# Fewer VectorE operations with two SBUF inputs in an attention and mixture-of-experts kernel, and a later turn of the row maxima

**Trace summary.** One profiled execution on the slowest core, in us unless ns is written; L12 is line 12 of the kernel. 1 busy time (PEld: TensorE's weight loads), 2 busy tenths in 40 slices (PEclk: granted clock), 3 DMA queues, 4 the chain that ended last, 5 costly groups with the idle time before them and its releaser, 6 DMA issues.

```text
span 1110.3 us, 25910 instructions
## 1 busy us (share of the span) xinstructions
PE 891.0 (80%) x9035; PEld 656.2 (59%) x9035; DVE 738.2 (66%) x2612; ACT 664.4 (60%) x1267; POOL 610.3 (55%) x518
## 2 busy tenths in 40 slices
PE   5668999899899999999999989874766757666626
PEld 2346777677677767767767767764444535555412
DVE  3557978998998998998998999981622212222206
ACT  4466887787788788787878878660202222222304
POOL 6033334367547557557637636746326756666655
PEclk9888999999999999999999999996867978877758
DMA  5565577554334434333443424004023433333237
GB/s 145 167 201 176 155 207 195 144 133 106 81 87 104 109 76 112 99 87 95 105 96 88 113 62 113 31 4 143 31 76 109 119 90 115 110 96 104 62 128 276
DMA packets 100466, 126.21 MB, mean 114 GB/s; under 512 B 18708, under 2 KB 61163, under 8 KB 99313
## 3 DMA queue, kind: packets, MB, share of 16 engines
q1 hardware_dynamic: 91120, 107.70, 35.2%
q0 software_dynamic: 9216, 16.86, 4.8%
HBM read 33.96 MB, written 42.24 MB: 69 GB/s over the span
## 4 chain that ended last, share of the span: by engine, by line
PE 41%; DVE 19%; another core or an unknown queue 11%; issue 10%; ACT 8%; SPq 5%; DMA 5%; DVEq 0%; POOL 0%; ACTq 0%; POOLq 0%
PE PS L1074 5%; PE PS L927 4%; SPq L1730 4%; PE PS L896 4%; DVE JUNK L1299 4%; PE PS L950 3%; PE PS L953 3%; DMA Q<-QL 2%; PE PS L916 2%; PE PS L971 2%; ACT PH L1166 2%; PE PS L972 2%; DVE PL L1324 2%; PE PS L973 2%
## 5 line engine op out<-in xcount | busy, mean ns | idle before, releaser
L1623 POOL TENSOR_TENSOR PL<-PF,PH 128x1024 f16<-128x1024 f32 x128 | 275.9, 2155 | 321.1 <-ACT PH L1166 306.8
L1299 DVE CUSTOM_DVE_ANT_0 JUNK<-PS,M 128x512 f16<-128x512 f32 (+3 forms) x512 | 237.5, 485 | 56.9 <-PE PS L927 55.6
L1160 ACT ACTIVATE PF<-PS 128x512 f32<-128x512 f32 (+1 forms) x384 | 187.7, 527 | 64.5 <-PE PS L953 58.0
L1656 POOL DMA_INDIRECT y_rows<-BIG,Q x160 | 155.8, 973 | 104.0 <-ACT BIG L1213 60.9
L1166 ACT ACTIVATE PH<-PF 128x1280 f16<-128x1280 f32 x128 | 161.9, 1265 | 0.0
L927 PE MATMUL PS<-K,Q 128*128 128x512 f16 (+3 forms) x512 | 132.5, 304 | 32.2 <-DMA Q<-QL 21.5
L950 PE MATMUL PS<-Q,K 128*128 128x512 f16 (+3 forms) x512 | 151.6, 304 | 5.0 <-ACT PF L1160 4.8
L1647 POOL DMA_INDIRECT xe_rows<-PAY,DEST x128 | 128.2, 1002 | 44.4 <-issue 30.9
L953 PE MATMUL PS<-Q,K 128*128 128x512 f16 (+3 forms) x512 | 148.8, 303 | 0.0
L971 PE MATMUL PS<-VH,PH 128*128 128x65 f16 x1280 | 139.0, 196 | 9.3 <-DVE Y L1347 8.7
L972 PE MATMUL PS<-VL,PH 128*128 128x64 f16 x1280 | 139.1, 195 | 0.0
(11 more groups left out here) (220 smaller groups left out, 2067.7 us busy)
## 6 DMA issues: line engine op xcount, KB each, us to landing
K<-KH SPq DMA_DIRECT2D x128, 128.0 KB, 2.3
Q<-QH SPq DMA_DIRECT2D x128, 128.0 KB, 2.4
xe_rows<-PAY SPq DMA_DIRECT2D x20, 520.0 KB, 3.8
Q<-xe_rows SPq DMA_DIRECT2D x32, 325.0 KB
K<-KL SPq DMA_DIRECT2D x64, 128.0 KB, 2.3
Q<-QL SPq DMA_DIRECT2D x64, 128.0 KB, 2.6
y_rows<-PAY SPq DMA_DIRECT2D x16, 512.0 KB, 4.8
K<-in_L_ffn_w_dram SPq DMA_DIRECT2D x96, 64.0 KB
```

The source lines that it names most:

```text
L1160: e.activation(PF[:, n % PBUF, c0:c0 + width], PS[:, k, 0:width], ACT.Exp).then_inc(s["c_exp"], 1)
L1299: e.tensor_tensor_reduce(JUNK[:, n_ttr % 2, 0:width], PS[:, 2 + k, c0:c0 + width], M0[:, 512 - width:512], 1.0, -3e38, ALU.add, ALU.max, M ...
L1623: e.tensor_tensor(PL[:, n % PBUF, PSPLIT:1280], PF[:, n % PBUF, PSPLIT:1280], PH[:, n % PBUF, PSPLIT:1280], ALU.subtract).then_inc(s["c_lp ...
L1656: e.indirect_dma_start(out=y4[:, :], out_offset=bass.IndirectOffsetOnAxis(ap=XE[:, x_ % 6, k, 128:129].bitcast(I32), axis=0), in_=OUT[:, x ...
```

**Old kernel.**

| | before |
|---|---|
| time, median of 3 (lowest to highest) | 1112.2 us (1111.62 to 1117.31) |
| the profiled execution: time, span | 1112.37 us, 1110.3 us |
| mean granted TensorE clock | 0.906 |
| busy: TensorE (PE) | 891.0 us (80%) |
| busy: VectorE (DVE) | 738.2 us (66%) |
| busy: ScalarE (ACT) | 664.4 us (60%) |
| busy: GpSimd (POOL) | 610.3 us (55%) |

**Reference program.**

```python
def _L0_attn_ref(x, Wq, Wk, Wv, Wo, null_k, null_v, logit_scale):   # H = 16 heads, D = 64
    q, k, v = ((x @ W).reshape(Bx, Tx, H, D).transpose(0, 2, 1, 3) for W in (Wq, Wk, Wv))
    k = jnp.concatenate([k, jnp.broadcast_to(null_k, (Bx, H, 1, D))], axis=2)
    v = jnp.concatenate([v, jnp.broadcast_to(null_v, (Bx, H, 1, D))], axis=2)
    scale = jnp.exp(logit_scale).reshape(1, H, 1, 1) / jnp.sqrt(jnp.asarray(D, x.dtype))
    att = jnp.einsum('bhtd,bhsd->bhts', q, k) * scale
    att = jnp.where(causal, att, jnp.finfo(att.dtype).min)      # the null key is always open
    w = jax.nn.softmax(att, axis=-1)
    y = jnp.einsum('bhts,bhsd->bhtd', w, v)
    return y.transpose(0, 2, 1, 3).reshape(Bx, Tx, H * D) @ Wo

def _L0_ffn_ref(x, wg, w1, w2, w3, sw1, sw2, sw3):
    w, idx = _gate(xf, wg)     # softmax over 32 experts, the best 4 of 8 groups, the best 4 experts
    # each expert takes at most cap = 640 rows: scattered by place, run through
    # silu(x w1) * (x w3) @ w2, weighted, and added back to the tokens
    z = jax.nn.silu(xf @ sw1) * (xf @ sw3) @ sw2
    return (y + z).reshape(shape)

x = L0_attn_x                                # (8, 512, 128) float32
x = _layernorm(x + _L0_attn_ref(...), axis=-1)
x = _layernorm(x + _L0_ffn_ref(...), axis=-1)
```

**Modification.**

- The low part `PL` of every head is made whole by GpSimd; VectorE's share of 256 columns is gone.
- The null score is no longer joined to the maxima by an operation of its own, but is the initial value of the reductions (except in unit 0, where it isn't ready in time).
- The null differences (`NMD`) and the shares of the null value (`R`) are made by GpSimd. A new step, `shares`, stands at the head of `unit_out`.
- The first layer norm is applied by ScalarE as a scale and a bias; GpSimd works out the bias (`SH1`) with two more small operations.
- The turn of the maxima stands `NGP` = 9 places behind their negation, 4 before; the null differences are placed after it, and their exponential 3 places behind them.

```diff
--- before.py
+++ after.py
@@ -29,14 +29,13 @@
 
 LM = 7
 PBUF = 3
-PSPLIT = 256
 SCAT = 2
 NUL = -9
 FR = 1024
 F0 = -5
 F1 = 1.0
 HOLD = 4
-NGP = 4
+NGP = 9
 NH = 16 * NB
 
 ORDER = (("copy v",), ("take y",), ("take y",), ("scores", 0), ("max", 0), ("take y",), ("place",),
@@ -92,8 +91,8 @@
     steps, marks = [], {}
     c = {name: count(name) for name in (
         "c_x", "c_pm", "c_am", "c_dm", "c_st", "c_mx", "c_pj", "c_pv", "c_exp", "c_hc", "c_aj", "c_ttr",
-        "c_lc", "c_lp", "c_dj", "c_dv", "c_dr", "c_y", "c_mrow", "c_xr", "c_pg", "c_xts", "c_sc", "c_fill", "c_ph",
-        "c_pz", "c_as", "c_dz")}
+        "c_lp", "c_dj", "c_dv", "c_dr", "c_y", "c_mrow", "c_xr", "c_pg", "c_xts", "c_sc", "c_fill", "c_ph",
+        "c_pz", "c_as", "c_dz", "c_nm", "c_sh", "c_na")}
     c |= {f"c_k{i}": count(f"c_k{i}") for i in range(4)} | {f"c_q{i}": count(f"c_q{i}") for i in range(4)}
 
     def step(*what):
@@ -233,14 +232,13 @@
         mx_free[k] = (("mx", n, part),)
 
     def row_max(u):
-        step("max all", u)
-        mark("mfin", u, by="c_dr")
-        yield
+        if u == 0:
+            step("max all", u)
+            mark("mfin", u, by="c_dr")
+            yield
         step("max negate", u)
         mark("ng", u, by="c_dr")
         yield
-        step("max null", u)
-        mark("nm", u, by="c_dr")
         yield from pause(NGP)
         yield from take()
         step("max turn", u, free)
@@ -251,6 +249,9 @@
         release(("mrow", u))
         mark("mdma", u, by="c_mrow", n=64)
         yield
+        step("max null", u)
+        mark("nm", u, by="c_nm")
+        yield from pause(3)
         step("null exp", u)
         mark("pn", u, by="c_aj")
         yield
@@ -272,7 +273,6 @@
 
     def low_p(n):
         step("low p", n)
-        mark("lc", n, by="c_lc")
         mark("lp", n, by="c_lp")
 
     def values(n, qs):
@@ -299,6 +299,8 @@
 
     def unit_out(u):
         b, g = divmod(u, 4)
+        step("shares", u)
+        mark("sh", u, by="c_sh")
         for pp in range(2):
             yield from take()
             step("y turn", u, pp, free)
@@ -345,7 +347,7 @@
         step("deviation", b)
         mark("rs", b, by="c_pg")
         yield from pause(12)
-        dv("normalize")
+        dv("normalize", by="c_na")
         yield from pause(6)
         yield from take()
         step("x1 turn", b, free)
@@ -664,7 +666,6 @@
     ONES = sb("ONES", [128, 128], BF16)
     NS = sb("NS", [128, 2, 4, 16], F32)
     MXV = sb("MXV", [128, 2, 4, 4], F32)
-    MM = sb("MM", [128, 2, 4, 4], F32)
     NG16 = sb("NG16", [128, 2, 80], F16)
     NMD = sb("NMD", [128, 2, 4, 4], F32)
     PN = sb("PN", [128, 3, 4, 4], F32)
@@ -676,6 +677,8 @@
     MV = sb("MV", [128, 4, 2], F32)
     VE = sb("VE", [128, 4], F32)
     RS = sb("RS", [128, 4], F32)
+    NME = sb("NME", [128, 4], F32)
+    SH1 = sb("SH1", [128, 4], F32)
     MHALF = sb("MHALF", [128, 4], F32)
     IO8 = sb("IO8", [128, 8, 4], F32)
     IO32 = sb("IO32", [128, 4, 32], F32)
@@ -735,7 +738,7 @@
     s_wh, s_wl = sem("s_wh"), sem("s_wl")
     l_wk, l_wq, l_ls, l_nc, l_wv, l_wo, l_wg, l_sw = (
         sem(n) for n in ("l_wk", "l_wq", "l_ls", "l_nc", "l_wv", "l_wo", "l_wg", "l_sw"))
-    s_ve0 = sem("s_ve0")
+    s_ve0, s_rs0 = sem("s_ve0"), sem("s_rs0")
 
     HIGH = {"k": 1, "q": 2, "v": 3}
 
@@ -958,7 +961,6 @@
                 u, j = divmod(n, 4)
                 h, vs = 2 * (j // 2) + j % 2, u % 2
                 w.wait_ge(*at("hc", n))
-                w.wait_ge(*at("lc", n))
                 w.wait_ge(*at("lp", n))
                 for half in range(2):
                     w.wait_ge(*at("vh", u, half))
@@ -981,7 +983,7 @@
                 i.then_inc(s["c_pm"], 1)
             elif name == "r turn":
                 b, free = a
-                w.wait_ge(*at("y", 16 * b + 15))
+                w.wait_ge(*at("sh", 4 * b + 3))
                 bank_free(free)
                 for q in range(4):
                     i = e.transpose(MISC[0:80, q * 128:(q + 1) * 128], R[:, b % 2, 16 * q:16 * q + 80], IDF[:, :])
@@ -1149,13 +1151,13 @@
                 u, = a
                 w.wait_ge(*at("nm", u))
                 w.wait_ge(*at("y", 4 * (u - 3) + 3))
+                w.wait_ge(*at("sh", u - 3))
                 e.activation(PN[:, u % 3, :, :], NMD[:, u % 2, :, :], ACT.Exp).then_inc(s["c_aj"], 1)
             elif name == "scores":
                 n, seg, k, _ = a
                 c0, width, _ = SEGS[seg]
                 w.wait_ge(*at("st", n, seg))
                 w.wait_ge(*at("hc", n - PBUF))
-                w.wait_ge(*at("lc", n - PBUF))
                 w.wait_ge(*at("lp", n - PBUF))
                 e.activation(PF[:, n % PBUF, c0:c0 + width], PS[:, k, 0:width], ACT.Exp).then_inc(s["c_exp"], 1)
             elif name == "high p":
@@ -1174,6 +1176,18 @@
                 w.wait_ge(*at("rT", b))
                 w.wait_ge(*at("wo", 4 * b - 1))
                 e.activation(RT[0:16, :], MISC[0:16, :], ACT.Copy).then_inc(s["c_am"], 1)
+            elif name == "normalize":
+                b, = a
+                w.wait_ge(*at("rs", b))
+                w.wait_ge(s_wl, 3)
+                w.wait_ge(s_wh, 3)
+                w.wait_ge(*at("uh", 0))
+                w.wait_ge(*at("ul", 0))
+                w.wait_ge(*at("wgt", 0))
+                for q in range(4):
+                    i = e.activation(X1[:, 4 * b + q, :], XA[:, b % 2, q, :], ACT.Identity, bias=SH1[:, q:q + 1],
+                                     scale=RS[:, q:q + 1])
+                i.then_inc(s["c_na"], 1)
             elif name == "x1 copy":
                 b, = a
                 w.wait_ge(*at("xT1", b))
@@ -1292,37 +1306,30 @@
                 ab, pp = j % 2, j // 2
                 w.wait_ge(*at("mx_pe", n, part))
                 w.wait_ge(s_const, 1)
-                w.wait_ge(*at("mfin", u - 2))
+                w.wait_ge(*at("ng", u - 2))
+                if u:
+                    w.wait_ge(*at("ns", u // 4))
+                null = 4 * (u % 4) + 2 * pp + ab
                 for q, c0 in MAX_TILES[part]:
                     width = 128 * (q + 1)
                     w.wait_ge(s["c_ttr"], n_ttr - 1)
                     e.tensor_tensor_reduce(JUNK[:, n_ttr % 2, 0:width], PS[:, 2 + k, c0:c0 + width], M0[:, 512 - width:512],
-                                           1.0, -3e38, ALU.add, ALU.max,
+                                           1.0, NS[:, u // 4 % 2, q, null:null + 1] if u else -3e38, ALU.add, ALU.max,
                                            MXV[:, u % 2, q, 2 * ab + pp:2 * ab + pp + 1]).then_inc(s["c_ttr"], 1)
                     n_ttr += 1
             elif name == "max all":
                 u, = a
                 w.wait_ge(*at("mx", 4 * u + 3, 2))
                 w.wait_ge(*at("ns", u // 4))
-                e.tensor_tensor(four(MM, u), four(MXV, u), null_of(u), ALU.max).then_inc(s["c_dr"], 1)
+                e.tensor_tensor(four(MXV, u), four(MXV, u), null_of(u), ALU.max).then_inc(s["c_dr"], 1)
             elif name == "max negate":
                 u, = a
-                w.wait_ge(*at("mfin", u))
+                w.wait_ge(*at("mx", 4 * u + 3, 2))
+                if u == 0:
+                    w.wait_ge(*at("mfin", u))
                 w.wait_ge(*at("mT", u - 2))
-                e.tensor_scalar(negated(u), MM[:, u % 2, :, :], -1.0, None, ALU.mult).then_inc(s["c_dr"], 1)
-            elif name == "max null":
-                u, = a
-                w.wait_ge(*at("ng", u))
-                w.wait_ge(*at("pn", u - 2))
-                e.tensor_tensor(four(NMD, u), negated(u).rearrange("p q (ab pp) -> p q ab pp", ab=2), null_of(u), ALU.add).then_inc(s["c_dr"], 1)
-            elif name == "low p":
-                n, = a
-                for seg in range(3):
-                    w.wait_ge(*at("exp", n, seg))
-                w.wait_ge(*at("hc", n))
-                w.wait_ge(*at("pv", n - PBUF))
-                e.tensor_tensor(PL[:, n % PBUF, 0:PSPLIT], PF[:, n % PBUF, 0:PSPLIT], PH[:, n % PBUF, 0:PSPLIT],
-                                ALU.subtract).then_inc(s["c_lc"], 1)
+                w.wait_ge(*at("nm", u - 2))
+                e.tensor_scalar(negated(u), MXV[:, u % 2, :, :], -1.0, None, ALU.mult).then_inc(s["c_dr"], 1)
             elif name == "take y 0":
                 n, = a
                 u, j = divmod(n, 4)
@@ -1335,6 +1342,7 @@
                 n, = a
                 w.wait_ge(*at("y0", n))
                 w.wait_ge(*at("y", n - 2))
+                w.wait_ge(*at("sh", n // 4 - 2))
                 e.reciprocal(RD[:, n // 4 % 2, n % 4, :], D4[:, n % 2, :]).then_inc(s["c_y"], 1)
             elif name == "take y 2":
                 n, = a
@@ -1346,10 +1354,6 @@
                 w.wait_ge(*at("rT", b - 2))
                 i = e.tensor_tensor(Y[:, u % 2, :, h * 64:(h + 1) * 64], acc[:, :, 0:64],
                                     RD[:, u % 2, j, :].unsqueeze(2).broadcast_to((128, 4, 64)), ALU.mult)
-                if j == 3:
```

(40 more changed lines are left out.)

**Effect.** New time over old: 1.0281, so slower.

The change makes the kernel slower: 1144.46 us (median of 9, 1140.78 to 1147.72) against 1112.45 us (median of 10), a ratio of 1.0281 with a 95% interval of 1.0259 to 1.0304. Forecast were 1097 us.

The account below looks back on a forecast made before the run. The prediction took TensorE, 94% busy in attention, to set the pace; regaining 16 of its 24.3 us of waits behind VectorE and losing 1 us elsewhere gave 1112.2 - 15 = 1097 us, 8 times in 10 between 1087 and 1112.

Parts of the forecast that it names:

- TensorE sets the pace in attention and loses 24.3 us there behind VectorE: Attention: TensorE 94% busy, idling 24.3 us behind VectorE from 60 to 735 us; 16 us counted on as regained.
- the sum: Whole kernel: 16 us regained of TensorE's waits, 1 us lost elsewhere, so 1112.2 - 15 = 1097 us.
- the 70 that were forecast: Attention: VectorE, 92% busy between 440 and 580 us, should fall to about 70% busy.
- The turn five places later: Turn of the maxima: more time for the negation, so most of the 14.5 us of TensorE waits there should go.
- GpSimd grows by 540 ns per head and still keeps up: GpSimd's subtraction: from 1024 to 1280 columns, 540 ns more per head, 47 us in the window, without falling behind.
- The forecast busy share of 77%: GpSimd in attention: busy share rising from about 60% to about 77%.
- The other side, 1134 us: Attention: ScalarE and value products wait on GpSimd, 1.2 us per unit, 38 us out against 16 in; slower given 0.10.
- The initial value is free: Row-maximum reductions: the maximum with the null score goes into the starting value of a reduction that runs anyway.

**Why the prediction was wrong.**

The main cause of the slowdown is the later places that the change gives to four small steps of the row maxima: the turn of the negated maxima by TensorE, the row made from it, the null differences (negated maximum plus null score) and their exponential. It isn't the work that the change moves off VectorE. With those places undone and all else of the change kept, the kernel took 1092.5 us, against 1116.4 for the kernel before (ratio 0.9817, interval 0.9748 to 0.9886) and 1144.5 for the full change. The places cost about 52 us, the moved work gives about 24. Of the 52, about 24 come from side work that the late turn pushes back, and about 31 from one operation of 0.22 us, the null differences, that stands behind a subtraction in GpSimd's queue where it stood ahead of it.

1. *TensorE sets the pace in attention and loses 24.3 us there behind VectorE; freeing VectorE gives some 16 of them back, 15 net.* The direction holds for the moved work alone, which gave 24 us, somewhat more. With the places undone TensorE waits 6.6 us for a score bank (before 9.8), and the waits before the turn, 14.5 us, don't occur any more. Its granted clock over 100 to 710 us is 1.00 there and 0.99 before, by an estimate (0.01 of 610 us) some 6 us that the sum had no term for. From 440 to 580 us VectorE is busy 73% of the time in the full change, about the 70 that were forecast, and 82% with the places undone. In the whole kernel it fell from 738.2 to 645.3 us in the full change, which shows that its load was not what made that kernel slow.

2. *The turn five places later gives the negation a few us more, so that most of 14.5 us of waiting goes.* This is the step that failed. The sum had 1 us for all that might be lost, and 52 us were. The step looked only at what waits in front of the turn, and not at what stands behind it. The turn stands five places further behind the negation, which is four places later, since the negation itself comes one earlier. The waits in front of it did go even at the early place. In this kernel the turn passes through a shared PSUM bank and a shared queue of small steps, so the turn of the next batch's x, the output products, the places and picks of the gate and the payload copies moved back, by 2 to 10 places of the fixed order; and the null differences were moved behind the turn in GpSimd's queue. Two parts were measured apart. With the four steps early and the bank merely given on five places later, the kernel took 1116.2 us, 24 more than 1092.5; TensorE's waits for a score bank rose from 6.6 to 20.6 us. With the turn early and only the null differences and their exponential late, it took 1123.2 us, 31 more. The two sum to 55 us, about the 52 of both together. (By the ratios to the kernel before, whose time was 1116.4 us beside one of them and 1117.7 beside the others, it is 20 and 27 us.) Even the kernel before, given nothing but the later turn, went to 1136.3 us against 1117.7 (ratio 1.0174, interval 1.0111 to 1.0238).

3. *Why the null differences' place costs 31 us.* With the exponential left late and the null differences alone put ahead of the subtraction (`PL`, the low part of a head) in GpSimd's queue, the time fell from 1123.6 to 1092.3 us (ratio 0.9729, interval 0.9688 to 0.977). Ahead of it, they wait for VectorE's negation and so hold the subtraction back; behind it, the subtraction of 2.6 us starts first, and the negation of 16 columns took up to 2.45 us, during the fourth unit (the last four heads of a batch) of six of the eight batches 1.84 us, where it takes 0.17. With the turn early, the turn waits for it: TensorE waited 11.5 us for the negation, in eight waits, and not at all once the null differences stood ahead again. ScalarE waited 11.8 us for the null differences behind the subtraction, and TensorE 8.2 us for a copy of Q that ScalarE makes behind them, against 1.3. Its granted clock over 100 to 710 us was 0.98 against 1.00, by an estimate (0.02 of 610 us) some 12 us: from 398 to 401 us, right behind one such wait, it was 0.50. These three come to about the 31 us, but they are sums of rounded shares and of waits that can overlap, and no run takes them apart. In the full change, where the turn is late, it is `Y` behind the negation that holds TensorE up: it waited 13.7 us for `Y`, 0.5 before. The Trainium skill ("SBUF — State Buffer", section "SBUF: two separate sides") says that VectorE and GpSimd share a pair of ports as an exclusive lock, which a GpSimd operation holds for its whole instruction against a VectorE operation that has two SBUF inputs or runs in a two-port mode. The trace agrees that VectorE is held until the end of the subtraction: the blocked negation ends at 398.10 us, the subtraction at 398.08, and the nine other long negations end as close. The negation has one SBUF input, so of the two cases only the mode could be the reason; no run here shows in which mode it ran. The negations account for about 15 us more of VectorE time in all (23.4 against 7.9 us).

4. *GpSimd grows by 540 ns per head and still keeps up.* It grew by 468 ns (from 2158 to 2626), somewhat less than estimated, and GpSimd does keep up: putting 256 columns back on VectorE gave 1148.5 us against 1116.4, no gain. The forecast busy share of 77% was too high: 80.38 of 140 us before are 57%, 47 us in 470 add 10 points, and the null differences and shares a few; measured were 69% (96.91 of 140 us), and 70% with the places undone. What the prediction lacked is that a subtraction that keeps up still shuts VectorE out while it runs, so that it matters what falls beside it. Where the gate steps were pushed back, one VectorE operation of 16 columns took 2618 ns instead of 165, while another, which had taken 1728, took 164.

5. *The other side, 1134 us, by ScalarE waiting for the null differences behind a subtraction and by the values waiting for the low part.* The time was near, 1144.5, and the null differences behind a subtraction were indeed half of it; but that the size came near is in part luck. The other half was pushed side work, of which this rival says nothing; ScalarE's wait was a part only (2.9 us attributed in the full change, 11.8 with the turn early), and the larger road led through VectorE's negation, of which it says nothing either. The values' wait for the low part was small: 2.2 us, once, with the places undone. The rival got too low a chance, because the diff moves the null differences behind the turn and this was read only for who waits for them, not for whom they had kept back.

6. *The initial value is free, since the reduction runs anyway.* It isn't: 546 ns against 485 for each of 496 reductions, 30 us of VectorE time. With the constant back the kernel took 1136.9 us against 1116.4 (ratio 1.0215, interval 1.0132 to 1.0299), against 1144.5 for the full change, so in that order it was worth 8 us at most by the medians, and the intervals overlap. What it costs in the kernel of 1092.5 us wasn't tried.

What stays open is how the 24 us of the pushed side work are shared out among the blocked gate steps (in the whole kernel VectorE spent 12 us more in picks and 15 in one row addition, and 10 us less in the row base), GpSimd's 4 us at the first scatter of each batch, and the later output products; these were not tried apart.

**What to carry to other kernels.**

When a step in a fixed order is moved, list all that queues behind it for the same bank or engine, and not only the wait in front of it: here a turn moved to save 14.5 us of waiting pushed work that cost 24, and the wait was gone without the move. A small operation that waits can be of use: by standing ahead of a long GpSimd operation it keeps that one from shutting VectorE out, and moving it away cost 31 us for 0.22 us of work. A change of several parts should be timed part by part, since one that gained 24 us lay hidden under one that lost 52.

**What the runs showed of the hardware.**

- A VectorE operation with one SBUF input and 16 columns (`NG`, float32 to float16) took up to 2.45 us when it started beside a GpSimd subtraction, and 0.17 us alone. All ten that took over 0.5 us in one kernel ended 0.03 to 0.04 us behind a subtraction. Freeing VectorE of operations with two SBUF inputs doesn't free it of GpSimd.
- The maximum reduction from PSUM takes 61 ns more when its initial value is read from a tile and isn't a constant: 546 against 485 ns on average. It is nearly the same at every width: 750 against 689 ns for 512 columns, 610 against 549 for 384, 479 against 418 for 256, 346 against 285 for 128.
- GpSimd's float32 subtraction with float16 output took 2158 ns for 1024 columns and 2626 for 1280, 22% more for 25% more columns.
- TensorE's granted clock fell from 1.00 to about 0.5 right behind two waits of together 2.6 to 3.3 us (0.50 from 398 to 401 us with the null differences late, 0.52 from 398 to 400 us in the full change), and over 100 to 710 us it was 1.00 in both kernels of 1092 us, 0.98 and 0.97 in these two.
